# Relative attention with a quantised FFN: zeros read from one row per partition, and the maxima's two DMAs issued by ScalarE

### Which function is being tuned?

```python
idx = clip(r[None, :] - r[:, None], -64, 64) + 64
rk, rv = embK[idx], embV[idx]
logits = einsum('bhqd,bhkd->bhqk', q, k) + einsum('bhqd,qkd->bhqk', q, rk)
w = softmax(logits, axis=-1)
out = einsum('bhqk,bhkd->bhqd', w, v) + einsum('bhqk,qkd->bhqd', w, rv)
s = out @ Wo.T + bo                       # xn is the input of both branches
h = silu(fp4_linear(xn, w_gate)) * fp4_linear(xn, w_up)
g = silu(fp4_linear(h, w_down))
return x + s * g
```

### Which lines change?

There are two parts. The zeros get a DRAM tensor of their own, `d_blank`, with one row of 4 x 64 zeros for each partition. It is written once at the start from the same zeroed columns in SBUF; `write_d` of the first three groups waits for that write too, by the count of the same semaphore. Window loads of edge groups read `d_blank` where they read one place of `d_skew` before. And the write and the load of the maxima, with their waits, move from SP's program to ScalarE's, to the same slots, at the end of ScalarE's work in the slot.

```diff
+        d_blank = nc.dram_tensor("d_blank", (P, GRP, MRP), F32).ap()
...
             for i in range(SRING):
                 zero_background(i)
+            sp.dma_start(d_blank.rearrange("p g c -> p (g c)"), zeros).then_inc(s_z, 16)
...
                 if g < SRING:
-                    sp.wait_ge(s_z, 16 * SRING)
+                    sp.wait_ge(s_z, 16 * (SRING + 1))
...
                     lo, hi = window_edge(g)
-                    blank = bass.AP(d_skew.tensor, d_skew.offset + WIN, [[0, P], [0, GRP], [1, hi - lo]])
-                    sp.dma_start(win[:, g % BRING, :, lo:hi], blank).then_inc(s_br[g % BRING], 16)
+                    sp.dma_start(win[:, g % BRING, :, lo:hi], d_blank).then_inc(s_br[g % BRING], 16)
...
# SP's functions and calls of write_maxima and load_maxima go; ScalarE gets
+            def write_maxima(m):
+                act.wait_ge(a_max, 2 * (m + 1))
+                act.wait_ge(v_max, 2 * (m + 1))
+                if m >= 2:
+                    act.wait_ge(s_ml, 16 * (m - 1))
+                act.dma_start(d_max[m % 2], maxT[:, :, :]).then_inc(s_mw, 16)
+
+            def load_maxima(m):
+                u, half = divmod(m, NH // HB)
+                act.wait_ge(s_mw, 16 * (m + 1))
+                if u >= 2 * QRING:
+                    act.wait_ge(t_st, NH * (u - 2 * QRING + 1))
+                dst = q_st[SHIFT:SHIFT + 3, u // 2 % QRING, half * HB:(half + 1) * HB, u % 2 * P:(u % 2 + 1) * P]
+                act.dma_start(dst, d_max[m % 2].rearrange("h a q -> a h q")).then_inc(s_ml, 16)
...
                     maxima_second(m - 1)
+                if at == 3 and 1 <= m <= HEADS // HB:
+                    write_maxima(m - 1)
+                if at == 5 and 1 <= m <= HEADS // HB:
+                    load_maxima(m - 1)
```

More of the change, by code:

```diff
@@ L509, in _ @@
                     write_d(REL_IN[n - 3])
[L510 to L514, removed]
                 if due_batch(n, 14):
```

### What does the profiler show before the change?

One profiled execution on the slowest core, in us unless ns is written; L12 is line 12 of the kernel. 1 busy time (PEld: TensorE's weight loads), 2 busy tenths in 40 slices (PEclk: granted clock), 3 DMA queues, 4 the chain that ended last, 5 costly groups with the idle time before them and its releaser, 6 DMA issues.

```text
span 599.5 us, 16749 instructions
## 1 busy us (share of the span) xinstructions
PE 425.8 (71%) x6527; PEld 309.7 (52%) x6527; DVE 365.0 (61%) x1063; ACT 279.5 (47%) x645; POOL 186.0 (31%) x271
## 2 busy tenths in 40 slices
PE   3306237896876888886677888886667798967884
PEld 1103114575655565664455665665446566754663
DVE  5984048786554577785464576884465577755621
ACT  3302316664533665554453654654345466643451
POOL 6250002143202342443223151624132053232333
PEclk9999999998887899998988999998799799989998
DMA  7582646475763475576755474476743566533000
GB/s 183 124 176 49 191 150 206 144 219 150 160 171 115 132 203 164 155 211 134 164 124 156 128 229 135 135 220 153 162 140 101 168 176 195 172 106 107 18 12 14
DMA packets 111310, 87.71 MB, mean 146 GB/s; under 512 B 23359, under 2 KB 110977, under 8 KB 111233
## 3 DMA queue, kind: packets, MB, share of 16 engines
q1 hardware_dynamic: 111233, 86.66, 52.7%
HBM read 46.64 MB, written 39.92 MB: 144 GB/s over the span
## 4 chain that ended last, share of the span: by engine, by line
DMA 34%; PE 23%; DVE 14%; issue 11%; SPq 8%; ACT 8%; POOL 2%; DVEq 0%; ACTq 0%; POOLq 0%
DMA rel_space<-d_skew 22%; PE p_pv L1279 4%; DMA d_max<-maxT 4%; DMA q_st<-d_max 3%; PE p_s L1230 3%; DVE f_e L1084 3%; DMA d_skew<-d_rows 3%; ACT pT L736 3%; PE p_t L1259 3%; DVE rel_space L969 3%; PE p_m L1156 2%; PE p_m L1342 2%; SPq L417 2%; PE p_rv L1301 2%; PE p_t L1256 2%
## 5 line engine op out<-in xcount | busy, mean ns | idle before, releaser
L969 DVE CUSTOM_DVE_ANT_1 rel_space<-p_s,rel_space 128x512 f32<-128x512 f32 x246 | 164.7, 677 | 185.6 <-PE p_s L1230 99.7
L736 ACT ACTIVATE pT<-p_t 128x512 f32<-128x512 f32 x256 | 149.4, 601 | 78.4 <-PE p_t L1261 78.0
L1230 PE MATMUL p_s<-k_st,q_st 96*128 96x128 bf16 (+2 forms) x448 | 108.1, 313 | 44.5 <-DVE maxima L969 27.8
L1256 PE MATMUL p_t<-q_st,k_st 99*128 99x128 bf16 x512 | 75.0, 230 | 53.4 <-DMA q_st<-d_max 49.1
L1259 PE MATMUL p_t<-ident,rel_space 128*128 128x128 f32 x512 | 106.2, 291 | 0.0
L1256 PEld LDWEIGHTS p_t<-q_st,k_st 99*128 99x128 bf16 x512 | 46.2, 103 | 82.7 <-DMA q_st<-d_max 51.7
L1230 PEld LDWEIGHTS p_s<-k_st,q_st 96*128 96x128 bf16 x448 | 45.1, 106 | 74.8 <-DVE maxima L969 39.4
L1261 PE MATMUL p_t<-q_st,shift 99*128 99x256 bf16 x256 | 74.6, 291 | 0.0
L1279 PE MATMUL p_pv<-pT,vv 128*9 128x128 f32 x2048 | 68.8, 276 | 0.0
L621 POOL TENSOR_TENSOR f_g<-f_g,f_e 128x352 f32<-128x352 f32 x16 | 15.0, 940 | 169.3 <-DVE f_e L1084 169.3
L756 ACT ACTIVATE d_rows<-p_r 128x512 f32<-128x512 f32 x64 | 38.3, 599 | 61.5 <-PE p_r L1217 46.6
(11 more groups left out here) (163 smaller groups left out, 729.0 us busy)
## 6 DMA issues: line engine op xcount, KB each, us to landing
d_skew<-d_rows SPq DMA_DIRECT2D x64, 512.0 KB, 7.2
rel_space<-d_skew SPq DMA_DIRECT2D x32, 512.0 KB, 4.2
rel_space<-d_skew SPq DMA_DIRECT2D x32, 384.0 KB, 5.9
rel_space<-d_skew SPq DMA_DIRECT2D x32, 128.0 KB, 10.6
d_parts<-qk_parts SPq DMA_DIRECT2D x12, 224.0 KB, 4.2
k_st<-d_parts SPq DMA_DIRECT2D x8, 336.0 KB
k_st<-d_parts SPq DMA_DIRECT2D x8, 224.0 KB
d_parts<-qk_parts SPq DMA_DIRECT2D x12, 128.0 KB, 2.4
```

Of the source, the lines that this page charges most:

```text
L736: act.activation(pT[:, n % PRING, :, :].rearrange("p a b -> p (a b)"), p_t[n % 2][:, :], ACT.Exp)\
L969: dve.tensor_tensor_reduce(two_blocks(JUNK_AT + n % 2 * WIN), p_s[n % 2][:, :].rearrange("p (a c) -> p a c", c=WIN), two_blocks(ZERO_AT), ...
L1230: last = pe.matmul(p_s[n % 2][:, i * P:end * P], stack(n), k_st[0:SHIFT, b % 2, h // 2, source[i]:source[i] + (end - i) * P], start=True, ...
L1256: pe.matmul(p_t[n % 2][:, i * P:(i + 1) * P], k_st[:, b % 2, h // 2, source[i]:source[i] + P], query_stack(n), start=True, stop=True)
```

### What were the times without the change?

| | |
|---|---|
| Median of 3 runs | 602.94 us (602.75 to 604.77) |
| The profiled execution | 601.26 us, of which the span shown is 599.5 us |
| Busy: PE, DVE, ACT, POOL | 425.8, 365.0, 279.5, 186.0 us |
| TensorE clock, mean granted | 0.938 |
| DMA | 87.71 MB, mean 146 GB/s, all issued by SP |
| Chain that ended last, by engine | DMA 34%, PE 23%, DVE 14%, issue 11%, SPq 8%, ACT 8% |

### What did the forecast say?

It took slow landing of edge-window zeros to hold the line, no engine being full. Profiled 601.26 - 75.4 (units) - 14 (start) + 6 (k parts) + 18 (ScalarE) = 535.9; median 1.7 above, so 538 us; range 515 to 568.

### Faster or slower?

New time over old: 0.9145, so faster.

The changed kernel takes 552.44 us, the median of four runs (550.07 to 554.37), beside 603.86 us for the kernel before (602.75 to 605.38). The ratio is 0.9145, with a 95% interval of 0.9099 to 0.9192. Executions that took over 1.5% more than the fastest of the same kernel enter no ratio. The profiled execution took 550.07 us, its span is 548.3. The prediction was 538, from a sum of 535.9 for the profiled execution, so 14.2 us have to be found in the steps.

What follows compares the result with a forecast made beforehand.

Steps and rivals of the forecast that it cites:

- The bound: Edge units: slow landing of window zeros holds the line, no engine full; removing it gives 75.4 us.
- What the new zeros cost: Edge window loads: whole window lands in 5 us, bounds 4.2 to 6.4; 5 is hidden, 6.4 costs 0.4 us.
- that address and not size: Edge-window zeros: 10.6 us landing comes from all 512 pieces reading the same 256 bytes of d_skew; v_bias cited as support.
- size of the pieces: Rival, edge-window zeros: 256-byte pieces are what is slow, zeros stay at 10 us; 593 us, chance 0.08.
- The start: Before unit 1: two delays by blocks of zeros shrink, gaining 14 us, bounds 5 and 18.
- ScalarE's cost: Maxima's DMAs and waits on ScalarE: 1.2 us a unit, 18 over 15 units, bounds 0 and 30.
- finds the write landed and pays only the issue: ScalarE's second wait, slot 5: write lands within 1.28 us, ScalarE arrives some 2 us after L978, so no waiting.
- the load no longer queues behind windows: Maxima's load on ScalarE: freed from SP's queue of windows; TensorE's 49.1 us wait for it should nearly vanish.
- that of the k parts: Edge units loading the next batch's k parts: 6 us of excess remains for three batches, at most 11.
- Maxima's load no faster: Rival, maxima's load on ScalarE: landing takes as long as before, +6 us, 544 us, chance 0.03.
- Slower by ScalarE waiting for its own write: Rival, ScalarE at slot 5: held by its write's landing, up to 112 us lost, 632 us, chance 0.05.
- Edge windows stay late: Rival, edge groups: windows land at 7 us or more, 1 us late in 24 of 32; 560 us, chance 0.15.

Runs made afterwards that it cites:

- run 1: Changed kernel with the maxima's write, load and waits back on SP, leaving only the new zeros; 518.84 us, ratio 0.8529.
- run 5: Zeros-only kernel (run 1) with all 512 pieces reading the same 256 bytes of d_blank; 610.88 us in one execution.
- run 3: Zeros-only kernel (run 1) with all partitions reading one 1 KB row of d_blank; 524.03 us in one execution.
- run 7: Zeros-only kernel (run 1), maxima's DMAs on SP, with ScalarE made to wait at the same two places as in the change; 527.11 us, ratio 0.8596.
- run 4: Changed kernel with SP waiting for the maxima's write to land before the next window; 532.51, 540.82, 544.35 and 544.71 us, no ratio.
- run 2: Changed kernel with zeros read from d_skew as before, so only the maxima's DMAs moved to ScalarE; 630.33 us, ratio 1.034.
- run 6: Changed kernel with k parts of the third and fourth sequence cut to 64 of 896 columns; 536.89 us in one execution.
- run 8: Zeros-only kernel (run 1) with the six k loads moved to slots away from the maxima's write; 518.91 us, ratio 0.8489.

### Why was the prediction right and where it was wrong?

- *The bound.* Right: the landing of the zeros held the line. With them at 4.3 us and nothing else changed (run 1) the kernel runs at 0.8529 and the edge units at the compute pace of 25.4, the pace which the prediction took from the steady unit.
- *What the new zeros cost.* Forecast 5 us for the edge window, bounds 4.2 to 6.4; 4.0 was measured for the zeros, from their own issue, in the kernel after, 4.3 in run 1. Why the old ones were slow was only half right: "that address and not size" holds as one place of 256 bytes read by all 512 pieces (run 5). A row common to all partitions is not slow (run 3), so the row per partition was not needed. v_bias fits that: its 384 pieces of 512 bytes read one place too, the same row three times. The rival "size of the pieces" is refuted: they have 256 bytes throughout.
- *The start.* Forecast 14 us (its two parts, 9 and 5.5, make 14.5), measured 94.58 - 80.88 = 13.7.
- *ScalarE's cost.* Forecast 1.2 us a unit. Steady unit 13 went from 25.4 to 26.65, and TensorE's waits on ScalarE from 11.5 to 32.3 us, 20.8 more, where 10 to 20 was named. For the steady units the size was right. The waits alone cost 0.5 (run 7); with the write landing in time and the DMAs issued by ScalarE the unit takes 26.3 (run 4), so by these differences some 0.4 goes with ScalarE's issuing and 0.3 with the later landing. Elsewhere the term was too large: the other eight units from 1 to 10 (1, 2, 4 to 6, 8 to 10) together took 2.5 us more in the kernel after than in run 1, 0.3 a unit.
- *The step that failed* is in part 2: that ScalarE at slot 5 "finds the write landed and pays only the issue", and that "the load no longer queues behind windows". The duration of 1.28 us was read from rows in which the write went out ahead of the window. The same change takes away the wait that gave this order. I counted that as SP being 0.9 us earlier with the window, a help, and did not ask what the earlier window would come in front of. The write then lands 3.2 to 3.5 us after its issue in most groups, and the load in units 3, 7 and 11 comes behind windows, products and k parts.
- *The term it spoiled* is that of the k parts, 6 us for three batches. It fits the zeros alone: 81.0 against 3 x 25.4 = 76.2, so 4.8. With the maxima on ScalarE the three units take 106.6. The forecast for them was 76.2 + 6 + 3.6 (ScalarE) = 85.8, so 20.8 are missing there. Smaller misses the other way make that the 14.2 of the total: units 1 and 2 took 2.7 less than forecast, units 12 to 15 1.7 less, and the six other units of the middle quads 2.1 less (for xn and q I had taken 3 us; units 4 and 8 took 28.2 and 28.1, 1.9 more than unit 12's 26.3). That 552 lies inside the range is in part luck: the room above 538 was made for late edge windows, and what filled it was something else.
- *What would show it.* TensorE's wait for q_st<-d_max was to "nearly vanish"; it fell from 49.1 to 21.3. It does vanish in run 1 (0.9), where the load is still on SP. The sign of being wrong, idle time of ScalarE ended by d_max<-maxT of more than 1 us per group, hardly showed: it is 7.1 us in 7 of the 32 groups, the longest 1.3. It was set on ScalarE, while most of the loss is TensorE waiting for the load.
- *The rivals.* "Maxima's load no faster" named the right place with a price of 6 us, taken from a landing "as long as before"; the landing got longer. The Trainium skill, page "DMA: Bandwidth & Descriptors", section "Issuing engines are not separate DMA queues", says that DMAs of all issuers share the same engines and that a second issuer saves only sequencer time; this case agrees that the second issuer brought no sooner landing: the load's 11.04 us in run 2 and 6.61 in the kernel after are on a queue of its own. "Slower by ScalarE waiting for its own write" had the mechanism, but at 3.3 us a write in the median it stays under the 4.7 from which it would turn the sign. Part 2 alone is slower all the same (1.034), by the load behind the slow zeros. That is also the situation which "The size of the pieces" priced at 593, a small gain: the 20 us that it counted back did not come, and TensorE's wait for the load grew to 72.9. "Edge windows stay late" is not what happened: in the kernel after VectorE waits for no window behind the start, and in run 1 it stands at the first head of 4 edge groups in units 3, 7 and 11, 5.3 us in all, where the rival had 24 (which on 538 make 562, not 560).

Of the 6.61 us of a load, most passes before its own packets start. The packets on q10 of the load issued at 251.55 run from 255.79 to 257.40, and TensorE goes on at 258.21. In the 4.2 us ahead of them the queues show packets of SP's q1 and none of q10 (packets, MB, share of 16 engines' time; a packet counts whole where it starts, so the share can pass 100%):

```profile
q1 hardware_dynamic: 952, 1.02, 103.8%
```

The steady write is alike: issued at 444.05, its packets run from 446.41 to 446.95, as the window issued at 443.57 ends, and the load follows at 447.55. In run 4, with no window ahead, a write issued at 434.50 has its packets from 435.25 to 435.40. So of the 2.2 us by which the write is later, some 1.6 pass before its first packet.

### What carries over to other kernels?

A wait that one queue loses was also an order: before moving a DMA to another issuer, list what the old issuer will now send ahead of it, and price the small DMA with that in front, since its duration in the old trace belongs to the old order. A small transfer on which a compute engine waits was helped here by issuing it first, not by a queue of its own. And a constant that many pieces of a DMA read should lie in more than one small place; one shared row of 1 KB was enough here. Of the kernels here the one to keep is kernel 1, with the zeros alone.

### What did the runs show of the hardware that was not expected?

- 512 reads of the same 256 bytes, 128 KB in all, land 10.3 to 11.0 us after issue (run 2, run 5); spread over 1 KB they land after 4.6 (run 3), over 128 KB after 3.7 to 4.5 (the kernel after and runs 1, 4, 6, 7, 8).
- A DMA of 6 KB on ScalarE's queue takes 6.61 to 7.14 us behind what SP's queue was given before it, and 11.04 behind the slow zeros, though the engines have a queue for each issuer. The Trainium skill, page "DMA: Bandwidth & Descriptors", section "Queues, rings and completion order", says that a DMA engine takes turns between the queues that have work for it, packet by packet, and also that a completion lands only after every earlier write of that engine, whichever queue it is from. By the first I would have expected packets of the load among the 952 of SP's queue in the 4.2 us behind its issue, and there are none; whether they stood ready in their queue all that time the trace does not show. The second can be only a small part here: the write's last packet ends at 446.95 and ScalarE issues the load, which waits for the landing, 0.6 us later, beside 0.4 in run 4.
- DMA engines busy 0.99 of the time (run 1, unit 7: 233 GB/s) hardly slowed a unit, 25.67 us beside 25.44, while at 0.62 the kernel after took 36.10: the order of the transfers decided, not their sum.
